# Unit 0's experts beside half 1's transforms, one route for batches 0 and 1, and table sums on GpSimd

## What was changed

1. Half 1's blocks share banks 4 and 5, in the order f0 f1 f2 f3 i0 f4 i1 f5 i2 i3 i4 i5 on TensorE; `experts(0)`, on bank 3, no longer waits for half 1's last copy.
2. Batches 0 and 1 are routed by one chain on up to 128 elements per partition, with one write of gates.
3. `table_sums` and `factor_sums` move from VectorE to GpSimd; ScalarE makes four products for each table width and four for the factors in place of two.
4. In the hole TensorE multiplies rows of zeros (`keep_running`), in eight trios that wait for marks of VectorE's inverse transform and moments.
5. `inverse_transform` is cut in four parts; for half 1 the last two come in slot 1. `moments1` of batches 2 and 3 and the turning of units 4 to 7 move to other slots (`NEXT_TURN`, `TURN_SLOT`).

The core of the diff:

```diff
+ROUTES_OF = [(0, 1), (2,), (3,), (4,), (5,), (6,), (7,)]
-TURNS = [(kind, half, i) for half in range(2) for kind in "fi" for i in range(BLOCKS)]
-ROUTE_SLOT = {1: 2, 3: 3, 5: 4, 7: 5, 9: 6, 11: 7}
-TURN_SLOT = {1: (4, 5), 2: (6, 7)}
+TURNS = [(kind, 0, i) for kind in "fi" for i in range(BLOCKS)] + [(turn[0], 1, int(turn[1])) for turn in (
+    "f0", "f1", "f2", "f3", "i0", "f4", "i1", "f5", "i2", "i3", "i4", "i5")]
+ROUTE_SLOT = {1: 1, 3: 2, 5: 3, 7: 4, 9: 5, 11: 6}
+TURN_SLOT = {3: (6, 7)}
+NEXT_TURN = {2: (4, 5)}
...
-        turn_ps = [ps[turn % 3 + 3 * half] for half in range(2) for turn in range(12)]
+        turn_ps = [ps[turn % 3] for turn in range(12)] + [ps[4 + turn % 2] for turn in range(12)]
```

TensorE's queue:

```diff
                 if n >= 2:
                     pe.wait_ge(normed, n - 1)
-                else:
+                if n == 1:
                     pe.wait_ge(z_kept, 24)
...
+                if n in NEXT_TURN:
+                    for k in NEXT_TURN[n]:
+                        channels(1, k)
+                    logits(ROUTES_OF[ROUTE_SLOT[n - 1]][0])
...
+            for count in (16, 20, 24, 28, 32):
+                pe.wait_ge(dve_inv[0], count)
+                keep_running(3)
+            for count in (NT, LN1_STEPS, LN1_STEPS + NT):
+                pe.wait_ge(dve_ln1, count)
+                keep_running(3)
             channels(1, 0)
             channels(1, 1)
+            half1_block("f", 1)
             logits(0)
+            channels(1, 2)
+            half1_block("f", 2)
             turn_logits(0)
+            channels(1, 3)
+            half1_block("f", 3)
+            logits(1)
             hidden_shared(0)
+            turn_logits(1)
+            half1_block("i", 0)
+            half1_block("f", 4)
             hidden_routed(0)
+            half1_block("i", 1)
+            half1_block("f", 5)
             turn_gates(0)
+            half1_block("i", 2)
             hidden_shared(1)
+            half1_block("i", 3)
+            half1_block("i", 4)
             hidden_routed(1)
+            half1_block("i", 5)
```

ScalarE's:

```diff
-                run(cosT[:, n:2 * n], sinT[:, 0:n], ACT.Copy, scale=im).then_inc(act_tab, 1)
-                run(sinT[:, n:2 * n], cosT[:, 0:n], ACT.Copy, scale=im).then_inc(act_tab, 1)
+                run(cosT[:, n:2 * n], cosT[:, 0:n], ACT.Copy, scale=re).then_inc(act_tab, 1)
+                run(tmp[0], sinT[:, 0:n], ACT.Copy, scale=im).then_inc(act_tab, 1)
+                run(sinT[:, n:2 * n], sinT[:, 0:n], ACT.Copy, scale=re).then_inc(act_tab, 1)
+                run(tmp[1], cosT[:, 0:n], ACT.Copy, scale=im).then_inc(act_tab, 1)
...
             def factor_products():
+                act.wait_ge(tab_sums, 2 * TABLES)
+                act.wait_ge(dve_inv[1], len(INV))
+                run(in_re, cosT[:], ACT.Copy, scale=phazor_init[:, 0:1]).then_inc(act_tab, 1)
+                run(factor[0], sinT[:], ACT.Copy, scale=phazor_init[:, 1:2]).then_inc(act_tab, 1)
+                run(in_im, cosT[:], ACT.Copy, scale=phazor_init[:, 1:2]).then_inc(act_tab, 1)
+                run(factor[1], sinT[:], ACT.Copy, scale=phazor_init[:, 0:1]).then_inc(act_tab, 1)
```

ScalarE, in `slot(n)` after `normalise(n - 1)` and `copy_gates`:

```diff
+                if n == 1:
+                    factor_products()
+                for k in (*NEXT_TURN.get(n + 1, ()), *TURN_SLOT.get(n + 1, ())):
+                    normalise1(k)
```

ScalarE, ahead of the slots:

```diff
+            keep_inverse(1, 0)
             exponentials(0)
             silu(0, 0)
+            table_products(3)
+            keep_inverse(1, 1)
             silu(0, 1)
             copy_gates(0)
             table_products(4)
+            silu(1, 0)
+            keep_inverse(1, 2)
             table_products(5)
+            keep_inverse(1, 3)
+            silu(1, 1)
             table_products(6)
+            keep_inverse(1, 4)
+            keep_inverse(1, 5)
+            for j in range(7, DOUBLINGS):
+                table_products(j)
```

GpSimd's:

```diff
+            def table_sums(j):
+                n, tmp = 1 << j, table_tmp(j)
+                pool.wait_ge(act_tab, 4 * (j - SMALL_TABLES + 1))
+                tt(cosT[:, n:2 * n], cosT[:, n:2 * n], tmp[0], SUB).then_inc(tab_sums, 1)
+                tt(sinT[:, n:2 * n], sinT[:, n:2 * n], tmp[1], ADD).then_inc(tab_sums, 1)
+            def factor_sums():
+                pool.wait_ge(act_tab, 4 * TABLES + 4)
+                tt(in_re, in_re, factor[0], ADD).then_inc(factored, 1)
+                tt(in_im, in_im, factor[1], SUB).then_inc(factored, 1)
...
                 if 0 <= n - 2 < GROUPS:
                     turn_state(n - 2)
+                if n == 1:
+                    factor_sums()
```

VectorE, in `slot(n)`:

```diff
+                if n == 1:
+                    inverse_transform(1, 2)
                 if 2 <= n + 1 < UNITS:
                     hidden(n + 1, 0)
...
+                if n == 1:
+                    inverse_transform(1, 3)
+                if n + 1 in NEXT_TURN:
+                    moments1(NEXT_TURN[n + 1][0] // 2)
...
-                if n == 2:
-                    factor_sums()
```

VectorE, ahead of the slots:

```diff
             moments1(0)
+            moments1(1)
             multiply_spectra(1, 0)
             forward_transform(1, 1)
             forward_transform(1, 2)
             multiply_spectra(1, 1)
             forward_transform(1, 3)
             multiply_spectra(1, 2)
+            multiply_spectra(1, 3)
+            route_first(0)
+            multiply_spectra(1, 4)
             route_second(0)
             hidden(0, 0)
             hidden(0, 1)
             multiply_spectra(1, 5)
+            hidden(1, 0)
+            inverse_transform(1, 0)
+            hidden(1, 1)
             scale_rows(0, {})
+            inverse_transform(1, 1)
             scale_rows(1, {})
```

More of the change, by code:

```diff
@@ L86, in constants @@
         "centre": (np.eye(P) - 1.0 / P).astype(np.float32),
-        "rank": np.tile(np.arange(EXPERTS, 0, -1, dtype=np.float32), (P, NT, 1)),
+        "rank": np.tile(np.arange(EXPERTS, 0, -1, dtype=np.float32), (P, 1, 1)),
     }
@@ L97, with gate_steps @@
 U_READY = {1: "V1", 5: "V5", 3: "V3", 2: "re2", 4: "re4", 0: "k6"}
+ROUTES_OF = [(0, 1), (2,), (3,), (4,), (5,), (6,), (7,)]
+ROUTE_OF = {batch: r for r, batches in enumerate(ROUTES_OF) for batch in batches}
 GATE_STEPS = 16
+def gate_steps(r):
+    return GATE_STEPS * r + (2 if r else 0)
 PAIRS = [(0, 6), (2, 2), (1, 4), (3, 4)]
@@ L121, in channel_turns @@
     for n in range(UNITS):
+        for k in NEXT_TURN.get(n, ()):
+            order.append((1, k))
         if 0 <= n - 2 < GROUPS:
@@ L550, in slot @@
                     between[3].append(lambda: channels(1, TURN_SLOT[n][1]))
-                if n in ROUTE_SLOT:
-                    between[3].append(lambda: logits(ROUTE_SLOT[n]))
+                if n in ROUTE_SLOT and n + 1 not in NEXT_TURN:
+                    between[3].append(lambda: logits(ROUTES_OF[ROUTE_SLOT[n]][0]))
                 if n == LAST:
@@ L803, in _ @@
             centre_weights(0)
-            for turn in range(6, 12):
-                keep_inverse(turn)
+            for i in range(BLOCKS):
+                keep_inverse(0, i)
             centre_weights(1)
@@ new lines, in route_first @@
+                dve.wait_ge(logits_turned, batches[-1] + 1)
+                for i, b in enumerate(batches):
+                    best(strips(peak[:, i * NT:(i + 1) * NT]), r_logit(b))
+                own(len(batches))
+                for i, b in enumerate(batches):
+                    at = slice(i * NT, (i + 1) * NT)
+                    tt(shifted[:, at].rearrange("p (j h) e -> p j h e", h=2), r_logit(b),
+                       strips(peak[:, at]).unsqueeze(3).to_broadcast([P, STRIPS, 2, EXPERTS]), SUB).then_inc(dve_gate, 1)
@@ L1229, in route_second @@
+                first_ = 2 * len(batches)
+                own(first_)
+                stt(key_, all_(shifted), 0.0, rank[:].to_broadcast([P, count, EXPERTS]), ALU.is_equal, MUL).then_inc(dve_gate, 1)
+                own(first_ + 1)
+                best(all_(top), key_)
+                own(first_ + 2)
+                tt(key_, key_, over_experts(all_(top)), ALU.is_equal).then_inc(dve_gate, 1)
             def route_second(r):
-                done = r * GATE_STEPS
+                batches = ROUTES_OF[r]
@@ L1233, in own, with all_, over_experts @@
+                done, count = gate_steps(r) + 2 * (len(batches) - 1), len(batches) * NT
                 def own(n):
                     dve.wait_ge(dve_gate, done + n)
+                def all_(tile):
+                    return tile[:, 0:count]
+                def over_experts(ap):
+                    return ap.unsqueeze(2).to_broadcast([P, count, EXPERTS])
+                key_, rest = (ap.rearrange("p (a e) -> p a e", e=EXPERTS)[:, 0:count] for ap in (r_key, r_rest))
+                ranks = rank[:].to_broadcast([P, count, EXPERTS])
@@ L1366, in _ @@
             forward_transform(1, 0)
-            inverse_transform(0, 0)
-            inverse_transform(0, 1)
+            for part in range(4):
+                inverse_transform(0, part)
             moments1(0)
+            moments1(1)
```

267 lines of the change are left out of this document (116 added, 151 removed).

## The computation

```
x = layernorm(x + irfft(rfft(x, 2n) * rfft(t, 2n))[:n])       # long convolution with 512 taps
x = layernorm(x + ffn0(x))
x = layernorm(x + real(ifft(fft(filt) * fft(x)) + past))       # filt = ph**t * ph_init, an exponential decay
x = layernorm(x + ffn1(x))

def ffn(x):                                                   # 8 experts, the 2 best per token
    shared = swiglu(x @ w_shared_in) @ w_shared_out
    probs = softmax(x @ w_gate + gate_bias); w = probs where among the top 2, else 0
    hid = swiglu(x @ w1_shared)
    return shared + sum(w[:, e:e+1] * (hid @ w2[e]) for e in range(8))
```

## Where the time went without the edit

| | us |
|---|---|
| median of 3 runs (lowest to highest) | 315.97 (315.77 to 316.29) |
| the profiled execution | 315.8 |
| its span | 314.0 |
| busy: PE, DVE, ACT, POOL | 272.8, 240.1, 153.4, 130.3 |

### Profiler output for the unedited kernel

The page is one execution under the profiler, slowest core; times in us unless marked ns, Lnnn a source line. Parts: engine busy times, 40 slices in busy tenths (PEclk is TensorE's granted clock), DMA queues, the critical chain, the costliest instruction groups (busy, mean ns, idle before and its releaser), DMA issues.

```text
span 314.0 us, 5258 instructions
## 1 busy us (share of the span) xinstructions
PE 272.8 (87%) x1776; PEld 224.4 (71%) x1776; DVE 240.1 (76%) x563; ACT 153.4 (49%) x521; POOL 130.3 (41%) x203
## 2 busy tenths in 40 slices
PE   8499922868988959976999999999999989999993
PEld 6488812545676855847696969788696958879893
DVE  2798699895999977989388969868995954776710
ACT  0309374247732258653476475647655562631332
POOL 3667707834000032158645756775477301101112
PEclk9789995999999979997999999999999999999998
DMA  7992000007666000290008401920680194079102
GB/s 203 324 349 70 0 0 0 0 3 290 253 269 235 32 1 3 97 418 25 0 6 369 168 1 25 424 94 1 247 328 0 27 420 164 0 276 331 37 2 67
DMA packets 19275, 43.64 MB, mean 139 GB/s; under 512 B 1968, under 2 KB 14256, under 8 KB 15024
## 3 DMA queue, kind: packets, MB, share of 16 engines
q1 hardware_dynamic: 16240, 41.56, 35.4%
q10 hardware_dynamic: 2880, 1.74, 2.0%
q0 software_dynamic: 128, 0.00, 0.0%
HBM read 40.94 MB, written 2.36 MB: 138 GB/s over the span
## 4 chain that ended last, share of the span: by engine, by line
PE 30%; POOL 23%; DVE 20%; issue 16%; ACT 7%; DMA 3%; SPq 1%; POOLq 0%; ACTq 0%; DVEq 0%
PE ps L501 12%; PE ps L418 7%; POOL second L976 3%; POOL second L971 3%; POOL second L972 3%; DMA third<-in_fwd 3%; POOL rs L954 3%; POOL second L964 3%; ACT xy L656 3%; POOL rs L935 2%; POOL second L965 2%; DVE third L1279 2%; PE ps L487 2%; PE ps L433 2%; DVE stats L1187 2%
## 5 line engine op out<-in xcount | busy, mean ns | idle before, releaser
L501 PE MATMUL ps<-w_out,third 128*128 128x128 f32 x704 | 90.4, 277 | 0.0
L501 PEld LDWEIGHTS ps<-w_out,third 128*128 128x128 f32 x704 | 85.0, 194 | 0.0
L1279 DVE TENSOR_TENSOR third<-ps,first 128x512 f32<-128x512 f32 x80 | 49.2, 682 | 0.4 <-issue 0.2
L931 POOL TENSOR_TENSOR ve<-ssq,eps 128x4 f32<-128x4 f32 x15 | 3.0, 201 | 68.2 <-ACT xy L707 68.2
L679 ACT ACTIVATE first<-ps 128x512 f32<-128x512 f32 x32 | 19.2, 599 | 24.8 <-PE ps L487 15.0
L433 PEld LDWEIGHTS ps<-ident,xy 128*128 128x128 f32 x96 | 11.9, 145 | 26.9 <-issue 21.0
L433 PE MATMUL ps<-ident,xy 128*128 128x128 f32 x96 | 15.1, 281 | 16.8 <-ACT xy L656 16.1
L924 POOL TENSOR_TENSOR rs_<-ve_,half_neg 128x8 f32<-128x8 f32 x4 | 6.6, 1660 | 54.0 <-DVE ve_ L1199 54.0
L501 PE MATMUL ps<-w_out,second 128*128 128x128 f32 x192 | 27.7, 282 | 0.0
L715 ACT ACTIVATE xy<-ps,rs 128x128 f32<-128x128 f32 x60 | 17.1, 368 | 20.2 <-POOL rs L935 20.2
L497 PE MATMUL ps<-w_out,first 128*128 128x128 f32 x128 | 25.1, 278 | 0.9 <-ACT second L639 0.9
(11 more groups left out here) (281 smaller groups left out, 587.3 us busy)
## 6 DMA issues: line engine op xcount, KB each, us to landing
first<-gates SPq DMA_DIRECT2D x32, 1024.0 KB, 6.9
out<-xy SPq DMA_DIRECT2D x7, 256.0 KB, 3.1
third<-in_inv SPq DMA_DIRECT2D x1, 1536.0 KB, 13.0
xy<-in_L_attn_x SPq DMA_DIRECT2D x8, 128.0 KB, 8.5
xy<-in_L_attn_x ACTq DMA_DIRECT2D x8, 128.0 KB, 8.8
third<-in_fwd SPq DMA_DIRECT2D x2, 512.0 KB, 9.7
w_out<-in_L_ffn_w SPq DMA_DIRECT2D x2, 512.0 KB
third<-in_fwd ACTq DMA_DIRECT2D x1, 512.0 KB, 4.9
```

The source lines that it names most:

```text
L501: last_ = mm(target[:, at], hs[(EXPERTS * n + e) % 16][:, at], w_out[l][:, 1 + e], start=False, stop=(e == EXPERTS - 1))
L1279: tt(hs[(EXPERTS * n + e) % 16], rows[:], wbc[n % 2][:, e], MUL).then_inc(scaled, 1)
```

## A guess before measuring

TensorE was taken to bound the late run, so the change was priced by unit 5's start: 145.0 against 152.97, 8.0 us, less 0.8 for handovers, net 7.2. 315.8 - 7.2 = 308.6 us, range 305.7 to 315.2.

## Timing with the edit

New time over old: 0.974, so faster.

The changed kernel takes 307.72 us (median of 4 runs, 306.58 to 308.23) beside 315.87 (314.8 to 316.29) for the kernel before: ratio 0.974, interval 0.970 to 0.978. Its profiled execution took 307.22 us, span 305.4. The forecast was 308.6.

What follows compares the result with a forecast made beforehand.

Steps and rivals of the forecast that it cites:

- The late stretch: TensorE from 150 to 300 us, busy 147.11 of 150: entering it x us earlier ends the kernel x earlier.
- the rival on the upper side: After 150 us, TensorE's 2.9 idle us shrink too, as GpSimd is 8 us ahead: 305.7 to 307, chance 0.04.
- Half 1 on two banks: Half 1's block ends slip 0.3 to 0.5 each over twelve, losing 3.6 to 6 us: 312.2 to 314.6, chance 0.15.
- handovers: Engine-to-engine delays left out of the walk: some 14 in the chain since 85.6, 0.05 to 0.06 each, 0.8 us.
- VectorE to unit 2's rows: VectorE from 85.6 to 109.3: 22.05 us of work in line plus 1.65; unit 2's scalings at 109.3 against 110.70.
- port term: GpSimd's table sums slow VectorE's unit 0 scalings (0.6) and seven butterflies (1.05) by the shared read port: 1.65 us.
- the rival of a port that blocks everything: GpSimd's sums block VectorE from 85 to 117 whatever its operands: 10.1 us added, 318.7, chance 0.11.
- Bank of its own for unit 0's experts: Frees TensorE's experts of a 0.94 us wait, but their first tile awaits the eighth scaling: worth nothing here.
- GpSimd's pair of factor sums: 1024 wide, taken as 5.0 us, from 111.2 to 116.2, needed at 125.5: covered by 9 us.
- Zeros in the hole: 24 multiplications in TensorE's idle time hold its clock at 1.00, blocks from 53 to 57 at full speed: about 1 us.
- The lower clock in slot 2: TensorE falls to clock 0.50 between 110.8 and 118, costing about 2 us: 310.6, chance 0.15 (to 312).
- Unit 5: Its first hidden matmul on TensorE starts at 145.0 against 152.97, 8.0 us earlier, net 7.2.

Runs made afterwards that it cites:

- one-column kernel: Changed kernel with GpSimd's table sums cut to one column each, order and waits kept: 307.38 us, ratio 0.973.
- with the clock held: Changed kernel with eight extra multiplications of the identity by weights on TensorE in slot 2: 307.18 us, ratio 0.975.
- wait for last copy: Changed kernel with unit 0's experts waiting again for half 1's last copy: 308.8 us, ratio 0.979.
- both clocks: Changed kernel with eight added multiplications in slot 2 and five more in the hole before half 1's first block: 305.96 us, ratio 0.970.

## Review

### Why the prediction was right

All predicted times are counted from the first moments, 46.66 in the earlier trace rows, since the prediction's walk began there.

- **The late stretch** passes on what it is given: shown by the last column of the table. TensorE's idle time in it shrank by 0.32 us, a small part of the 2.9 of the rival on the upper side.
- **Half 1 on two banks:** unit 0's rows were forecast at 38.9, and came at 38.5. The handovers did not add up, and even with the hole at the lower clock it was 40.1, so that rival fell. The last copy ended at 40.3 (85.98), with 40.7 forecast. A route operation on 128 elements took 0.27 to 0.30, as taken, but for two of 0.38 and 0.44.
- **VectorE to unit 2's rows:** 23.7 us forecast, 23.76 measured. Its port term was 1.65, measured 1.86 by the one-column kernel; the PSUM-fed rows of unit 1 took the usual 1.87 for three beside the 512-wide sums, so the rival of a port that blocks everything fell. The Trainium skill (SBUF — State Buffer, SBUF: two separate sides) names exactly this case, a VectorE operation with two inputs in SBUF against a GpSimd operation that reads SBUF, where the first holds the port for its whole instruction; the trace agrees on which of these lose, with 0.94 in place of 0.42 for the butterflies and 1.87 unchanged for the rows read from PSUM. But the prediction's "for two-SBUF-input operations only" is too narrow: a small operation with one input took 0.67 us in place of 0.17 beside a GpSimd sum, in the kernel before with the zeros:

```profile
57.66 0.67 DVE L1200 TENSOR_SCALAR nm_<-sums 128x8 f32<-128x8 f32 x1
```

- **Bank of its own for unit 0's experts:** worth nothing, as forecast, and shown.
- **GpSimd's pair of factor sums:** 5.0 taken, 4.67 measured, and covered by 11.1 us (114.70 to 125.81).
- **Zeros in the hole:** worth 1.05 to 1.46 us, with about 1 forecast, but not in every execution. The step that failed is "I take it that they do here": in three of seven profiled executions the clock had fallen to 0.50 at half 1's first block.
- **The lower clock in slot 2** was a rival with 0.15. It happened, with a wait of 2.03, below the 2.3 that was held against it. Experts(2) were forecast at 73.2 and started at 74.4; with the clock held they start at 73.0. It cost 1.36 us at unit 5 in this pair of traces, with about 2 forecast.
- **Unit 5:** the walk said 98.3 without handovers and 99.1 with 0.8 of them; measured 99.04, and 97.68 with the clock held. So the handovers were not needed and the walk was 0.65 too long; 0.8 and 0.65 together stood by chance for the clock's 1.36. The end is right for a reason that is partly wrong.
- **The start:** 0.98 us of the span's gain is an earlier start, of which the walk had none, and 0.35 is the rest behind unit 5. Without the two the forecast's 308.6 would have met 308.55 (307.22 + 0.98 + 0.35).

Where the gain comes from was priced in pieces, and the pieces do not add. The whole change brings 7.27 us at unit 5; without the factor move it brings 0.18 (106.31 to 106.13); the factor move alone brings 3.41 (106.31 to 102.90). What was put down as VectorE's 2.5 us was in truth the condition for the rest: the first drive starts only when the factor is there, so an earlier front only lengthens TensorE's wait, and that wait costs the clock behind it as well. What the common route, the new order of half 1's blocks and the moved moments each bring to the front has no run of its own.

### What to carry to other kernels

Price a move by what the moved result releases, not by its duration: 2.5 us of VectorE's work held up the gain of everything ahead of it. Behind TensorE's waits of 2.03, 3.73 and 5.17 us much of the next work ran at half the clock here: count that work's time too, and fill such a wait with multiplications, up to the moment when the real work starts (the clock held in both traces of slot 2 that had them, and fell in the seven that had not). Where two kernels differ by one or two per cent, count from a mark behind the loads, since the start varies by itself.

### What had not been expected of the hardware

- **The start varies by 3.4 us.** The first moments come between 44.65 us (wait for last copy) and 48.02 (both clocks) in twelve executions, and these two kernels are the same up to there. Most of it lies in a load, since TensorE's first wait for `in_fwd` ended 2.56 us apart in the two:

```profile
11.68 2.07 PE L407 MATMUL ps<-third 128*128 128x128 f32 x8 [2.81 <-DMA third<-in_fwd]
```

```profile
14.24 2.08 PE L407 MATMUL ps<-third 128*128 128x128 f32 x8 [5.18 <-DMA third<-in_fwd]
```

It ended at 12.48 in the changed kernel and at 12.84 in the one before; over all twelve the order is that of the moments only roughly (11.63 and 45.37 without zeros).
- **The clock's fall is not the kernel's alone.** The same instructions after the same zeros left the first block at 1.97 us in four executions and at 3.4 to 3.5 in three.
- **GpSimd at half VectorE's pace.** A 1024-wide sum of two tiles took 2.36 us on GpSimd and 1.22 on VectorE, 1.93 times. The Trainium skill (GPSIMD Engine Reference, Performance versus the Vector engine) gives 1.96 for 2048 elements, and the trace agrees; off the path, the slower engine was the right one.
